# A two-group variance chain, with later stages and longer rings, in the second pipeline of a graph network kernel

### What is the reference?

```python
    h = (h - mean) * jax.lax.rsqrt(var + BN_EPS) * gamma + beta   # batch norm of layer 2
    h = jax.nn.relu(h)
    h = h @ W2.T + b2
    return x + jax.nn.relu(h)
...
x = _layernorm(x + _L2_gnn_ref(...), axis=-1)                     # 2x + relu(h), then normalised
x = _layernorm(x + _L3_gnn_ref(...), axis=-1)                     # x + agg + x @ Wskip + bskip, normalised
```

### Which lines change?

The normalisation moves from lag 4 to lag 6, the skip product from 6 to 8, the output from 8 to 12. The variance chain, the power and the factor operation are done in every second step, on 16 columns: two groups' row statistics and two groups' skip statistics. The factor operation moves behind the skip statistics. The ring of sums grows from 2 to 4 buffers and that of skip results from 3 to 5. The pipeline has four more steps.

```diff
--- before.py
+++ after.py
@@ -47,7 +47,8 @@
 BATCHES = M + 4
 UNITS = 2 * EG
 K2 = EG + NG
-STEPS2 = K2 + 8
+STEPS2 = K2 + 12
+BATCHES2 = K2 // 2 + 4
 SPARE = N + EP
 BEATS = NG // 2
 BEATS_ALL = BEATS + 4
@@ -99,11 +100,12 @@
         self.first = stage(1)
         self.second = stage(2)
         self.sum = stage(3)
-        self.norm = stage(4)
-        self.skip = stage(6, False)
-        self.out = stage(8, False)
-        self.batch = s - 3 if 0 <= s - 3 < K2 + 3 else None
-        self.past = s - 4 if 0 <= s - 4 < K2 + 3 else None
+        self.norm = stage(6)
+        self.skip = stage(8, False)
+        self.out = stage(12, False)
+        i, odd = divmod(s - 4, 2)
+        self.batch = i if not odd and 0 <= i < BATCHES2 else None
+        self.past = i if odd and 0 <= i < BATCHES2 else None
 
 
 class Step:
@@ -264,9 +266,9 @@
 
         xin6 = [xin[:, 0], xin[:, 1], at[:, 0], at[:, 1], gr[:, 0], gr[:, 1]]
         xT2, r2b, rl2, y2 = ([w[n][:] for n in pair_of] for pair_of in
-                             (("h", "xh1"), ("r", "xh2"), ("ms", "ma"), ("x1", "msg")))
+                             (("h", "xh1"), ("r", "xh2"), ("ms", "ma"), ("x1", "msg", "f0", "f1")))
         xC3, cT2 = [oA[:, 0], oA[:, 1], w["xb"][:]], [w["n2"][:], w["xc"][:]]
-        z3, o3 = [ub[:, 0], ub[:, 1], w["xhs"][:]], [s2b[:, 0], s2b[:, 1], w["hraw"][:]]
+        z5, o3 = [ub[:, 0], ub[:, 1], w["xhs"][:], oB[:, 0], oB[:, 1]], [s2b[:, 0], s2b[:, 1], w["hraw"][:]]
 
         def rows4(ap):
             return ap.rearrange("(p r) d -> p r d", r=R)
@@ -750,9 +752,9 @@
                 if q.batch is not None:
                     i = q.batch
                     pool.wait_ge(c_var, 5 * (i + 1))
-                    ge(pool, c_xc, min(i - 1, K2))
-                    ge(pool, c_out, i - 4 - EG)
-                    inverse_root(rn[:, i % 2, 0, 0:8], vv[:, 0:8]).then_inc(c_pow, 1)
+                    ge(pool, c_xc, min(2 * i - 2, K2))
+                    ge(pool, c_out, min(2 * i - 8 - EG, NG))
+                    inverse_root(rn[:, i % 2, 0, :], vv[:]).then_inc(c_pow, 1)
                 for t in (2 * q.s, 2 * q.s + 1):
                     if t < ET:
                         gather(newd_i[:, t:t + 1], newest, dst_i[:, t:t + 1], newd_got)
@@ -1169,12 +1171,12 @@
             def step2(q):
                 if q.out is not None:
                     k, n = q.out, q.out - EG
-                    act.wait_ge(c_nm, k + 4)
+                    act.wait_ge(c_nm, k // 2 + 4)
                     ge(act, c_ost[n % 3], 16 * (n // 3))
-                    b = (k + 3) % 2
+                    b, at0 = (k // 2 + 1) % 2, 8 + R * (k % 2)
                     for r in range(R):
-                        last = A.activation(o3[n % 3][:, r, :], z3[n % 3][:, r, :], ACT.Identity,
-                                            scale=rn[:, b, 0, 4 + r:5 + r], bias=rn[:, b, 1, 4 + r:5 + r])
+                        last = A.activation(o3[n % 3][:, r, :], z5[n % 5][:, r, :], ACT.Identity,
+                                            scale=rn[:, b, 0, at0 + r:at0 + r + 1], bias=rn[:, b, 1, at0 + r:at0 + r + 1])
                     last.then_inc(c_out, 1)
                 if q.first is not None:
                     k = q.first
@@ -1596,27 +1598,23 @@
                     k = q.sum
                     rows = X[:, k * R:k * R + R, :] if k < EG else xin6[(k - EG) % 6]
                     dve.wait_ge(c_back, k + 1)
-                    ge(dve, c_xc, k - 1)
-                    V.scalar_tensor_tensor(out=y2[k % 2], in0=rows, scalar=2.0, in1=pT2[:].rearrange("p (r d) -> p r d", r=R),
+                    ge(dve, c_xc, k - 3)
+                    V.scalar_tensor_tensor(out=y2[k % 4], in0=rows, scalar=2.0, in1=pT2[:].rearrange("p (r d) -> p r d", r=R),
                                            op0=ALU.mult, op1=ALU.add).then_inc(c_y, 1)
                 if q.skip is not None:
                     n = q.skip - EG
                     dve.wait_ge(c_mm3, n + 1)
-                    ge(dve, c_out, n - 2)
-                    V.tensor_tensor(z3[n % 3], pm4[:].rearrange("p (r d) -> p r d", r=R), bcast(bsr), ALU.add).then_inc(c_z, 1)
+                    ge(dve, c_out, n - 4)
+                    V.tensor_tensor(z5[n % 5], pm4[:].rearrange("p (r d) -> p r d", r=R), bcast(bsr), ALU.add).then_inc(c_z, 1)
                 if q.sum is not None:
                     k = q.sum
                     dve.wait_ge(c_y, k + 1)
-                    rows_stats(st[:, k % 2, 0:4, :], lambda r: y2[k % 2][:, r, :], c_st1)
-                if q.past is not None:
-                    i = q.past
-                    dve.wait_ge(c_pow, i + 1)
-                    V.scalar_tensor_tensor(out=rn[:, i % 2, 1, 0:8], in0=ch_s[:, 0:8], scalar=-0.5, in1=rn[:, i % 2, 0, 0:8],
-                                           op0=ALU.mult, op1=ALU.mult).then_inc(c_nm, 1)
+                    at0 = R * (k % 2)
+                    rows_stats(st[:, k // 2 % 2, at0:at0 + R, :], lambda r: y2[k % 4][:, r, :], c_st1)
                 if q.norm is not None:
                     k = q.norm
-                    dve.wait_ge(c_nm, k + 1)
-                    b = k % 2
+                    dve.wait_ge(c_nm, k // 2 + 1)
+                    b, at0 = k // 2 % 2, R * (k % 2)
                     if k >= EG:
                         n = k - EG
                         ge(dve, c_t3, n - 2)
@@ -1625,29 +1623,35 @@
                     else:
                         to = X[:, k * R:k * R + R, :]
                     for r in range(R):
-                        last = V.tensor_scalar(to[:, r, :], y2[b][:, r, :], rn[:, b, 0, r:r + 1], rn[:, b, 1, r:r + 1],
-                                               ALU.mult, ALU.add)
+                        last = V.tensor_scalar(to[:, r, :], y2[k % 4][:, r, :], rn[:, b, 0, at0 + r:at0 + r + 1],
+                                               rn[:, b, 1, at0 + r:at0 + r + 1], ALU.mult, ALU.add)
                     last.then_inc(c_xc, 1)
                 if q.skip is not None:
-                    n = q.skip - EG
+                    k, n = q.skip, q.skip - EG
                     dve.wait_ge(c_z, n + 1)
-                    rows_stats(st[:, q.batch % 2, 4:8, :], lambda r: z3[n % 3][:, r, :], c_st2)
+                    at0 = 8 + R * (k % 2)
+                    rows_stats(st[:, (k // 2 + 1) % 2, at0:at0 + R, :], lambda r: z5[n % 5][:, r, :], c_st2)
+                if q.past is not None:
+                    i = q.past
+                    dve.wait_ge(c_pow, i + 1)
+                    V.scalar_tensor_tensor(out=rn[:, i % 2, 1, :], in0=ch_s[:], scalar=-0.5, in1=rn[:, i % 2, 0, :],
+                                           op0=ALU.mult, op1=ALU.mult).then_inc(c_nm, 1)
                 if q.batch is not None:
                     i = q.batch
                     b = i % 2
-                    ge(dve, c_st1, min(i + 1, K2))
-                    ge(dve, c_st2, min(i - 2 - EG, NG))
+                    ge(dve, c_st1, min(2 * i + 2, K2))
+                    ge(dve, c_st2, min(2 * i - 4 - EG, NG))
                     ge(dve, c_nm, i)
-                    V.tensor_tensor(ch_d[:, 0:8], st[:, b, 0:8, 1], st[:, b, 0:8, 4], ALU.subtract).then_inc(c_var, 1)
-                    V.scalar_tensor_tensor(out=ch_m[:, 0:8], in0=st[:, b, 0:8, 2], scalar=128.0 * LN_EPS, in1=st[:, b, 0:8, 5],
+                    V.tensor_tensor(ch_d[:], st[:, b, :, 1], st[:, b, :, 4], ALU.subtract).then_inc(c_var, 1)
+                    V.scalar_tensor_tensor(out=ch_m[:], in0=st[:, b, :, 2], scalar=128.0 * LN_EPS, in1=st[:, b, :, 5],
                                            op0=ALU.add, op1=ALU.add).then_inc(c_var, 1)
                     dve.wait_ge(c_var, 5 * i + 1)
-                    V.scalar_tensor_tensor(out=ch_q[:, 0:8], in0=ch_d[:, 0:8], scalar=0.25, in1=ch_d[:, 0:8],
+                    V.scalar_tensor_tensor(out=ch_q[:], in0=ch_d[:], scalar=0.25, in1=ch_d[:],
                                            op0=ALU.mult, op1=ALU.mult).then_inc(c_var, 1)
-                    V.tensor_tensor(ch_s[:, 0:8], st[:, b, 0:8, 1], st[:, b, 0:8, 4], ALU.add).then_inc(c_var, 1)
+                    V.tensor_tensor(ch_s[:], st[:, b, :, 1], st[:, b, :, 4], ALU.add).then_inc(c_var, 1)
                     dve.wait_ge(c_var, 5 * i + 3)
                     ge(dve, c_pow, i)
-                    V.scalar_tensor_tensor(out=vv[:, 0:8], in0=ch_m[:, 0:8], scalar=1.0 / 128.0, in1=ch_q[:, 0:8],
+                    V.scalar_tensor_tensor(out=vv[:], in0=ch_m[:], scalar=1.0 / 128.0, in1=ch_q[:],
                                            op0=ALU.mult, op1=ALU.add).then_inc(c_var, 1)
 
             for s in range(STEPS2):
```

### What does the profiler show before the change?

How to read it: one execution, slowest core, us unless ns; L and a number is a source line. 1 busy time by engine, 2 the same in 40 slices (tenths; PEclk the granted TensorE clock), 3 DMA queues, 4 the chain that set the end, 5 groups by cost and what they waited for, 6 DMA issues and landing times. The chain is left out here.

```text
span 2818.1 us, 46819 instructions
## 1 busy us (share of the span) xinstructions
PE 2272.1 (81%) x12335; PEld 1603.5 (57%) x12335; DVE 2183.1 (77%) x8365; ACT 1784.6 (63%) x3624; POOL 2130.1 (76%) x1720
## 2 busy tenths in 40 slices
PE   2999999999999999998862466655888888588884
PEld 1767677676666666766651454523666666344442
DVE  3777777777777777888853699867999999588886
ACT  2788887877777777544431577733888888433331
POOL 5899999989999998577882678778757773457775
PEclk9999999999999999999975688878999999788776
DMA  3433332221212121133238666535455555201110
GB/s 72 92 102 116 106 98 84 79 68 58 67 57 67 58 67 45 34 40 44 39 40 249 194 202 197 168 93 150 165 175 193 194 193 167 71 23 34 35 37 24
DMA packets 289692, 281.66 MB, mean 100 GB/s; under 512 B 52606, under 2 KB 201454, under 8 KB 289449
## 3 DMA queue, kind: packets, MB, share of 16 engines
q1 hardware_dynamic: 246249, 234.17, 26.7%
q0 software_dynamic: 43200, 44.70, 7.9%
HBM read 137.89 MB, written 142.34 MB: 99 GB/s over the span
## 5 line engine op out<-in xcount | busy, mean ns | idle before, releaser
L619 POOL TENSOR_TENSOR rn<-chv,mhalf 128x8 f32<-128x8 f32 (+3 forms) x429 | 755.8, 1770 | 286.6 <-DVE chv L1650 133.1
L872 PE MATMUL pm<-Wf,gT 128*128 128x128 f32 x3936 | 459.5, 275 | 0.0
L872 PEld LDWEIGHTS pm<-Wf,gT 128*128 128x128 f32 x3936 | 451.3, 192 | 12.9 <-issue 12.9
L840 PE MATMUL pm3a<-w_n,Wf 128*128 128x512 f32 x492 | 265.1, 621 | 20.6 <-ACT gT L1046 20.4
L840 PE MATMUL pm3b<-w_n,Wf 128*128 128x512 f32 x492 | 251.4, 592 | 0.0
L1125 ACT ACTIVATE w_n<-pT,cols 128x512 f32<-128x512 f32 x123 | 95.6, 777 | 245.7 <-PE pT L805 245.7
L805 PE MATMUL pT<-ident,w_xh 128*128 128x128 f32 x1032 | 167.8, 286 | 99.8 <-DVE w_xh L1388 46.7
L805 PEld LDWEIGHTS pT<-ident,w_xh 128*128 128x128 f32 x1032 | 119.8, 144 | 182.1 <-DVE w_xh L1388 73.9
L1046 ACT ACTIVATE gT<-pm3a,bf1c 128x512 f32<-128x512 f32 x246 | 167.2, 680 | 52.3 <-PE pm3a L840 52.3
L1050 ACT ACTIVATE oB<-ub,ynm 128x128 f32<-128x128 f32 x392 | 181.2, 489 | 0.0
L1382 DVE SCALAR_TENSOR_TENSOR rn<-chs,rn 128x4 f32<-128x4 f32 x127 | 22.3, 176 | 201.1 <-POOL rn L619 201.1
(11 more groups left out here) (326 smaller groups left out, 6355.4 us busy)
## 6 DMA issues: line engine op xcount, KB each, us to landing
table_y<-oB SPq DMA_DIRECT2D x97, 256.0 KB, 2.0
xin<-in_x_dram SPq DMA_DIRECT2D x66, 256.0 KB, 2.6
table_c<-oA SPq DMA_DIRECT2D x65, 256.0 KB, 2.0
out_dram<-s2b SPq DMA_DIRECT2D x65, 256.0 KB, 2.0
table_y<-X SPq DMA_DIRECT2D x51, 256.0 KB, 3.8
gT<-table_y SPq DMA_DIRECT2D x38, 256.0 KB, 4.4
xin<-table_b SPq DMA_DIRECT2D x34, 256.0 KB, 2.8
table_b<-s2b SPq DMA_DIRECT2D x33, 256.0 KB
```

What stands on the lines that cost most here:

```text
L619: return POOL.tensor_tensor(out, in_, mhalf[:, 0:in_.shape[-1]], ALU.pow)
L840: pe.matmul(pm3[c % 2][:], Wf1[:, c * P:(c + 1) * P], f(w["n2"][:]), start=True, stop=True).then_inc(mm3_done, 1)
L872: mm = pe.matmul(pm4[:, r * D:(r + 1) * D], gT[:, c, r * P:(r + 1) * P], Wf2[:, c, :], start=(c == 0 and r == 0), stop=(c == 3), skip_grou ...
```

### How fast was the old version?

| what | value |
| --- | --- |
| median of 3 runs | 2821.12 us (2819.08 to 2822.73) |
| the profiled execution: time, span | 2819.83 us, 2818.1 us |
| busy over the span: PE, DVE, ACT, POOL | 81%, 77%, 63%, 76% |
| first and last sum of the second pipeline start at | 1848.72 us, 2413.78 us |
| last four output activations begin, last stage's first gather | 2432.19 us, 2437.29 us |
| busy in 2200 to 2300 us: PE, DVE, ACT, POOL | 86.58, 96.36, 85.06, 76.02 us |
| busy in 1850 to 1950 us (edge groups): PE, DVE, ACT, POOL | 56.37, 79.53, 36.72, 86.66 us |

### Did it help?

Change in run time: -0.61%.

The kernel after takes 2804.7 us (median of 4 runs, 2802.62 to 2805.09) against 2821.93 us for the kernel before on the same chip: ratio 0.9939, 95% interval 0.9926 to 0.9951. It is 17.2 us faster; 2812 us was forecast. The profiled execution took 2804.76 us and its span is 2802.5 us.

A forecast was written before the change was run, and what follows sets the result against it. The prediction took VectorE to bound the node steps before, and VectorE waiting for TensorE in steps losing the chain. Node steps -16, edge steps -3, drain +10 gave -9 us: 2812 us, 8 times in 10 between 2801 and 2822 us.

The forecast's parts named there:

- -16 us in the node steps: Second pipeline, 98 node groups: 0.17 us less a step, 16 us in all.
- -3 us in the edge steps: Edge steps, where GpSimd is nearly full: at most 0.2 us a step saved on its power, 3 us in all.
- +10 us in the drain: Last sum to last output, some 18 us before: two more normalising steps and two powers of 2.90 us add 10 us.
- The 0.17 us a step: Node steps of 4.76 us: 4.57 us expected without the chain, 4.62 us with it on 16 columns.
- 0.19 us in every second step and 0.14 us in the others: Node steps: 4.57 us where the chain goes, 4.62 us where the chain on 16 columns stays, from 4.76 us.
- the whole 0.19 us: Half from skip product to normalisation's end: loses the factor operation, 0.19 us, now behind the skip statistics, covered by TensorE's trip.
- VectorE sets the pace: Node steps of the kernel before: VectorE, busy 96% of steps of 4.76 us, was said to bound them.
- halving the chain gives little: Node steps: of VectorE's 0.3 to 0.4 us a step saved, most is off the path; VectorE then waits for TensorE.
- The loop after: Node steps losing the chain: VectorE waits for TensorE, whose half stays 2.02 us; the half through normalisation loses 0.19 us.

### Why was the prediction right in time and wrong in what set the step?

**The time.** 2812 us was forecast and 2804.7 us measured, in the range, but the gain of 17.2 us is nearly twice the 9 us that were forecast. The forecast of -9 us was the sum of -16 us in the node steps, -3 us in the edge steps and +10 us in the drain. The traces show -19.5, -4.6 and +11.4 us, -12.7 us together, and -2.9 us in parts of the kernel that the change doesn't touch (+1.3 us ahead, -4.2 us in the last stage). Those parts are the same code in all kernels that were profiled here, and their starts and lengths differed among these by up to 7.2 and 4.2 us, so nothing of the -2.9 us can be put down to the change. The 0.17 us a step that the prediction took off was right in size for the steady steps, 89 of which fell by 0.168 us on average, 15.0 us in all; in part that was luck. The prediction had 0.19 us in every second step and 0.14 us in the others, where the chain was to set the pace; in fact an undisturbed step of either kind lost 0.20 us (4.77 to 4.57 us), and longer normalisations, which the prediction didn't have, took some of it back. The other 4.5 us of the node steps came from the first eight, which the prediction didn't set apart.

**The main cause.** Before and after, the node step is set by one loop: VectorE normalises, TensorE transposes those rows and then makes the next sum's transposes and the skip product (2.02 us from its first transpose to VectorE's skip sum, the same in both kernels), and VectorE goes from the skip sum over the statistics to the next normalisation. This second half fell from 2.74 to 2.54 us in undisturbed steps. Two things left it. The normalisation no longer reads factors that VectorE wrote just before it, which had cost 0.13 us: with the later lags and longer rings alone the half is 2.62 us, and the mean of the steady steps fell from 4.778 to 4.654 us. And the factor operation, 0.06 us from start to start, now lies on the other side of the loop, where TensorE's trip covers it: with the full change the mean is 4.610 us. It is 0.04 us and not 0.08 us below the run with the lags alone, as many normalisations last longer while GpSimd issues gathers. That this second part is the factor operation's is read from the order of starts; no run moved that operation alone. The prediction had put the whole 0.19 us down to moving it, and most of that came from the later lags.

The rest of the gain lies where GpSimd is full, in the edge groups and the first eight node steps. In the four kernels with one power for two groups those eight steps took 32.0 to 33.6 us, in the four with a power in every step 36.9 to 38.5 us.

**"VectorE sets the pace" was the step that failed.** The prediction said so of the node steps of the kernel before. I took it from VectorE's 96% busy and from the skip sum starting just as the sum ended. In the kernel before, VectorE's skip sum waited for TensorE in 81 of the 89 steady steps, by some 0.11 us: with TensorE's transposes of the normalised rows moved behind the skip product (and ScalarE's copy of them moved too) the kernel before fell from 4.775 to 4.660 us a step (mean of all 97) and to 2812.8 us in all. The profile shows only 1.2 us of idle time ahead of the 42 skip sums of 200 us, as VectorE starts an operation 0.08 us ahead of the last one's end when nothing holds it, and a start just behind that end doesn't look idle. The sign is the gap from start to start: 0.71 us with the wait and 0.60 us without.

**That halving the chain gives little was right, and more so than forecast.** I expected TensorE's trip to hide it in the steps that lose the chain and VectorE to set the others, at 4.62 us. VectorE waits at the skip sum in both: putting the chain's five operations back into every step left the kernel at 2804.0 us and the mean node step at 4.569 us, against 4.574 us. Where no gather disturbs them, the two steps of a pair are equal. What one power for two groups goes with is the stretch where GpSimd is full. In the edge groups a pair of steps held two powers of 1.68 us and lasted 8.30 us (two steps of 4.15 us); with one power of 3.08 us it lasts 7.9 or 8.1 us. With the later lags alone the edge stretch stayed at 101.1 us; with the full change it is 97.2 us, and with the five chain operations back in every step 97.8 us, so these are not what counts there. Of the 4.6 us between the kernel before and the one after, 2.8 us lie in the first six steps (23.0 to 20.2 us) and 1.8 us in the 19 behind them. Why the first six are so much shorter wasn't tested.

**The loop after was named rightly.** With the same two moves in the kernel after, the mean node step fell from 4.574 to 4.439 us and the kernel to 2790.1 us, with VectorE's work unchanged. A part of that, an estimated 0.04 us in the steady steps (4.610 us on average against 4.57 us undisturbed), is that its steady normalisations all take 1.10 to 1.11 us. With ScalarE's copy moved to behind its first activation instead, the kernel took 2825.1 us: a new loop of 4.84 us, through that copy, set the step. With the copy out of it I expected 4.25 to 4.35 us: the next loop, from ScalarE's second activation through TensorE back to it, holds it at 4.48 to 4.49 us in steady steps.

**The drain** was 1.4 us longer than forecast. The later lags alone made it 32.0 us from 23.5 us, so 8.5 of the 11.4 us are theirs. The rest goes with the output's further lag and the second power: the last output now waits for two powers of 2.90 us behind the last skip sum, and waited for one of 1.64 us. Those two weren't told apart.

The Trainium skill, in "VectorE: DVE Perf Modes", section "The DRAIN you can't avoid", says that the next operation doesn't start before the 8-stage pipe has emptied, and adds that one which isn't held starts earlier, with a pointer to the section "Two Vector instructions with no wait between them". By that addition the traces agree: operations with nothing to wait for start 0.08 us before the end that is shown for the last one. The Trainium skill says in the same section of "VectorE: DVE Perf Modes" that a semaphore after each of eight copies cost nothing. Here a wait for a small result just written costs 0.13 us, so for such an operation the measurement decides.

Open: what the factor operation behind the skip statistics would give with the chain in every step, on 8 columns and with a power each, wasn't tried; and why the last stage, whose code is the same, was 4.2 us shorter in the profiled execution isn't known; with other edits to the kernel after it lasted up to 380.0 us, so the change alone doesn't explain it.

### What carries over to other kernels?

An engine that is 96% busy need not set the step: look for the loop that goes through the in-order queues of two engines, and measure each half from a start on one engine to a start on the other. Then an operation taken off is worth its time only if it lies on that loop; moving one from the binding half to the covered half, or letting an operation read what was written a step ago instead of just before it, can be worth more than doing a chain half as often. Set the first steps of a stretch apart from the steady ones before a mean is read: here 4.5 of 19.5 us lay in eight of 97. When one loop is taken away by a new order, follow the new order round once for the next loop before counting the gain: here two orders with the same products differed by 35 us.

### What did the runs show of the hardware?

- VectorE: two operations on 512 columns that read PSUM, with nothing to wait for start 0.60 us apart though each shows 0.68 us. In the kernel before, where the second waited for TensorE, they were 0.71 us apart, with 1.2 us of idle time shown for 42 of them. Skip sums that waited last 690 to 692 ns on average, those that didn't 683 ns, so the duration tells them apart too.
- VectorE: a normalisation that reads an 8-column factor tile written just before it starts 0.19 us after the writer; one that reads factors of an earlier step, 0.06 us.
- VectorE: with the full change a normalisation took 1.10 us undisturbed and up to 1.28 us in steps where GpSimd issued gathers; the cause is open.
- GpSimd: the power on 8 columns takes 1.64 to 1.68 us and on 16 columns 2.90 to 3.08 us, so one for two groups saves only 0.3 to 0.4 us a pair. VectorE's chain operations show 0.16 to 0.18 us on 16 columns and 0.17 us on 8.
